# Second operands laid out by half fields, and the two half products added before the row sums

## The diff under test

The batch goes in four quarters of 256 samples. The second operand of most steps is a "quad": four fields of which 32 features each stand on the 128 partitions, the lower halves in one tile and the upper halves in another. A step holds, for the two fields of a moving pair, both halves against one quad. The two half products can be added elementwise, and the sum of the two goes through one row sum in place of two. That addition is done for 44 of the 112 quad groups: 7 each in the second and third quarters on VectorE, and the last 2 of the third with all 28 of the fourth on GpSimd. The others send both halves through the row sums. The quads are written from the pairs by DMAs that ScalarE issues, 8 for each quad. Pairs inside one quad go as before, in "inner" groups. Products lie in six buffers of a group each; all the matmuls of the steps are of 256 columns. The first eight loads of the matrices wait for gathers, and the head weights are made ahead of the first transposes.

```diff
+QUADS = FIELDS // 4
+SPLIT = EMB // 2
...
+QUAD_ORDER = tuple(range(QUADS - 1, -1, -1))
+WIDTH = 256
+PIECES = BATCH // WIDTH
+TILES_A_PIECE = WIDTH // P
...
+QUAD_STEPS = [[("quad", _m, _q)] for _at, _m in enumerate(PAIR_ORDER) for _q in QUAD_ORDER[:_at // 2]]
+INNER_STEPS = []
+for _half in (QUAD_ORDER[0:4], QUAD_ORDER[4:8]):
+    _twos = (_half[1::-1], _half[3:1:-1])
+    INNER_STEPS += [[("full", 2 * q, 2 * q + 1) for q in two] for two in _twos]
+    INNER_STEPS += [[("lone", 2 * q, 2 * q + 1) for q in two] for two in _twos]
+GROUP_STEPS = 2
+QUAD_GROUPS = len(QUAD_STEPS) // GROUP_STEPS
+_quads = [("quads", k) for k in range(QUAD_GROUPS)]
+_inners = [("inners", k) for k in range(len(INNER_STEPS) // GROUP_STEPS)]
+GROUP_ORDER = _quads[:6] + _inners[:2] + _quads[6:26] + _inners[2:] + _quads[26:]
+GROUPS = len(GROUP_ORDER)
+def group_steps(g):
+    kind, k = GROUP_ORDER[g]
+    return (QUAD_STEPS if kind == "quads" else INNER_STEPS)[GROUP_STEPS * k:GROUP_STEPS * (k + 1)]
...
+POOL_FOLDS_FROM = 94
+FOLDED_BY = {}
+for _piece in range(PIECES):
+    for _g, (_kind, _k) in enumerate(GROUP_ORDER):
+        if _kind == "quads":
+            if GROUPS * _piece + _g >= POOL_FOLDS_FROM:
+                FOLDED_BY[_piece, _g] = "pool"
+            elif _piece > 0 and _k % 4 == 0:
+                FOLDED_BY[_piece, _g] = "dve"
...
+LAGS = {None: 3, "dve": 4, "pool": 6}
+BATCHES = [(piece, (g, g + 1)) for piece in range(PIECES) for g in range(0, GROUPS, 2)]
+BATCH_END = [GROUP_END[piece, groups[-1]] for piece, groups in BATCHES]
...
+GROUP_BUFFERS = 6
+GROUP_COLS = GROUP_STEPS * BANK_COLS
...
+        gathered = sb("gathered", [P, GATHER_CELLS, TILES_A_PIECE, P])
+        pairs_sb = sb("pairs_sb", [P, 2, FPAIRS, WIDTH])
+        quads_sb = sb("quads_sb", [P, 2, QUADS, 2, WIDTH])
...
+        products = sb("products", [P, GROUP_BUFFERS, GROUP_COLS])
...
+        def quad_products(piece, g):
+            return products[:, buffer_of(piece, g), :].rearrange("p (d i c w) -> p d i c w", d=2, i=GROUP_STEPS, c=2)
+        def quad_tile(piece, g, part, block):
+            first = part * BANK_COLS + block * WIDTH
+            return products[:, buffer_of(piece, g), first:first + WIDTH]
...
+        def both_parts(piece, g):
+            return [products[:, buffer_of(piece, g), BANK_COLS * part:BANK_COLS * (part + 1)] for part in range(2)]
+        def sums_bank(tile):
+            return row_sums[:, tile // (ROW_TILES - 1), 0:WIDTH]
...
+            load_kernels(0)
+            for load in range(1, KERNEL_SLOTS):
+                sp.wait_ge(pair_gathered[load - 1], 16 * 2 * TILES_A_PIECE)
                 load_kernels(load)
...
+            for piece, g in FOLDS["pool"]:
+                first, second = both_parts(piece, g)
+                pool.wait_ge(product_ready, GROUP_END[piece, g] + 1)
+                nc.gpsimd.tensor_tensor(first, first, second, ALU.add).then_inc(group_folded["pool"], 1)
...
+                if pairs[0] % 2 == 0 and pairs[-1] > 1:
+                    act.wait_ge(take_copied, k + 1)
+                    for q in reversed(range(max(pairs[0] // 2, 1), pairs[-1] // 2 + 1)):
+                        for field in range(4):
+                            for part in range(2):
+                                row = EMB * (field % 2) + SPLIT * part
+                                nc.scalar.dma_start(quads_sb[SPLIT * field:SPLIT * (field + 1), home, q, part, :],
+                                                    pairs_sb[row:row + SPLIT, home, 2 * q + field // 2, :]
+                                                    ).then_inc(quad_ready[q], 16)
...
+            def fold(piece, g):
+                first, second = both_parts(piece, g)
+                dve.wait_ge(product_ready, GROUP_END[piece, g] + 1)
+                nc.vector.tensor_tensor(first, first, second, ALU.add).then_inc(group_folded["dve"], 1)
...
+                if kind == "quad":
+                    dve.wait_ge(quad_ready[n], 16 * 8 * (piece + 1))
+                    second = quads_sb[:, home, n, :, :].unsqueeze(2)
+                    nc.vector.tensor_tensor(quad_products(piece, g)[:, :, i, :, :], inner[:, :, :, :],
+                                            second.to_broadcast([P, 2, 2, WIDTH]), ALU.mult
+                                            ).then_inc(product_ready, 1)
...
+                if i == 0 and g > 0 and FOLDED_BY.get((piece, g - 1)) == "dve":
+                    fold(piece, g - 1)
...
+            def reduce_quads(piece, g):
+                _, k = GROUP_ORDER[g]
+                tile, position = k // POSITIONS, k % POSITIONS
+                columns = quad_selector[:, 28 - 4 * position:60 - 4 * position]
+                by = FOLDED_BY.get((piece, g))
+                if by:
+                    pe.wait_ge(group_folded[by], FOLDS[by].index((piece, g)) + 1)
+                if tile < ROW_TILES - 1 and position == 0 and ROW_TILES * piece + tile > 0:
+                    pe.wait_ge(sums_copied, (ROW_TILES - 1) * piece + tile)
+                parts = 1 if by else 2
+                for part in range(parts):
+                    for s in range(4):
+                        last = matmul(sums_bank(tile)[32 * s:32 * s + 32, :], columns, quad_tile(piece, g, part, s),
+                                      start=tile < ROW_TILES - 1 and position == 0 and part == 0,
+                                      stop=part == parts - 1 and (position == POSITIONS - 1 or k == QUAD_GROUPS - 1),
+                                      tile_position=(0, 32 * s))
+                return last
...
+            pe.wait_ge(head_inputs_loaded, 16 * 4)
+            make_head_weights(0, 0)
+            make_head_weights(1, 1)
             pe.wait_ge(identity_loaded, 16)
             take(0)
             make_head_bias()
...
+                for i in range(2):
+                    kind, m, n = units[i % len(units)]
+                    at = STEP_COLS * (k % STEPS_A_LOAD) + P * i
                     for chunk in range(2):
                         rows = slice(EMB * chunk, EMB * (chunk + 1))
                         moving_pair = n if kind == "lone" and chunk == 1 else m
-                        last = matmul(bank_pair(FILL_OF_STEP[k])[:, chunk, width * i:width * (i + 1)],
+                        last = matmul(bank_pair(FILL_OF_STEP[k])[:, chunk, WIDTH * i:WIDTH * (i + 1)],
                                       kernels[rows, load % KERNEL_SLOTS, at:at + P],
-                                      fields[rows, moving_pair, cols], start=True, stop=True,
+                                      pairs_sb[rows, piece % 2, moving_pair, :], start=True, stop=True,
                                       tile_position=(EMB * chunk, 0))
```

More of the change, by code:

```diff
@@ new lines @@
+GROUP_STEPS = 2
[7 more added lines that the diff above has]
+    return (QUAD_STEPS if kind == "quads" else INNER_STEPS)[GROUP_STEPS * k:GROUP_STEPS * (k + 1)]
+PIECE_STEPS = [(g, i, units) for g in range(GROUPS) for i, units in enumerate(group_steps(g))]
@@ new lines @@
+STEPS = [(piece, *step) for piece in range(PIECES) for step in PIECE_STEPS]
+GROUP_END = {(step[0], step[1]): k for k, step in enumerate(STEPS)}
+POSITIONS = 8
+ROW_TILES = 4
+ROWS = ROW_TILES * P
+INNER_ROW = 4 * (QUAD_GROUPS - (ROW_TILES - 1) * POSITIONS)
+INNER_TILES = [(k, i) for k, units in enumerate(INNER_STEPS) for i in range(4 if units[0][0] == "full" else 2)]
+INNER_SERIAL = {tile: d for d, tile in enumerate(INNER_TILES)}
+DENSE_ROW = INNER_ROW + 2 * (len(INNER_TILES) // 4)
+DENSE_ROWS = 32 - DENSE_ROW
@@ L51, with quad_row, inner_row @@
+def quad_row(k, block, n):
+    return k // POSITIONS * P + 32 * block + 4 * (k % POSITIONS) + n
+def inner_row(tile, parity):
+    d = INNER_SERIAL[tile]
+    return (ROW_TILES - 1) * P + 32 * (d % 4) + INNER_ROW + 2 * (d // 4) + parity
+STEP_COLS = 2 * P
+STEPS_A_LOAD = 2
+LOAD_COLS = STEPS_A_LOAD * STEP_COLS
+LOADS_A_PIECE = len(PIECE_STEPS) // STEPS_A_LOAD
+LOADS = PIECES * LOADS_A_PIECE
 KERNEL_SLOTS = 8
-GATHER_SLOTS = 8
+GATHER_CELLS = 16
 BANK_PAIRS = 3
 BANK_COLS = 2 * HALF
[L57 to L65, removed]
@@ L69 @@
[L69 to L81, removed]
@@ L82 @@
-REDUCE_AFTER = {}
[L83 to L99, removed]
+POOL_FOLDS_FROM = 94
@@ new lines @@
+FOLDED_BY = {}
[6 more added lines that the diff above has]
+                FOLDED_BY[_piece, _g] = "dve"
+FOLDS = {engine: [group for group, by in FOLDED_BY.items() if by == engine] for engine in ("dve", "pool")}
+LAGS = {None: 3, "dve": 4, "pool": 6}
+BATCHES = [(piece, (g, g + 1)) for piece in range(PIECES) for g in range(0, GROUPS, 2)]
@@ new lines, with buffer_of, batch_that_frees @@
+BATCH_END = [GROUP_END[piece, groups[-1]] for piece, groups in BATCHES]
+REDUCE_AFTER = {}
+_after = 0
+for _b, (_piece, _groups) in enumerate(BATCHES):
+    _after = max(_after, BATCH_END[_b] + max(LAGS[FOLDED_BY.get((_piece, g))] for g in _groups))
+    REDUCE_AFTER.setdefault(min(_after, len(STEPS) - 1), []).append(_b)
+GROUP_BUFFERS = 6
```

(169 more changed lines are left out.)

185 lines of the change are left out of this document (56 added, 129 removed).

## The computation

```python
e = jnp.stack([tbl_0[ids[:, 0]], tbl_1[ids[:, 1]], ..., tbl_31[ids[:, 31]]], axis=1)
rows, cols = np.triu_indices(num_fields, k=1)
p = feat_emb[:, rows, :]
q = feat_emb[:, cols, :]
pij = jnp.einsum('bpe,dpe,bpd->bp', p, kernel, q)
z = pij @ W.T + b
h = jnp.concatenate([z, dense_ctx], axis=1)
h = jnp.maximum(h @ W_top1 + b_top1, 0.0)
h = jnp.maximum(h @ W_top2 + b_top2, 0.0)
y = h @ W_top3
```

## The kernel as it stood

| | |
|---|---|
| median of 3 runs | 461.46 us (460.73 to 462.01) |
| the profiled execution, its own time | 459.14 us |
| its span | 457.2 us |
| PE busy | 430.1 us, 94% of the span |
| DVE busy | 303.4 us, 66% |
| POOL busy | 241.9 us, 53% |
| ACT busy | 34.3 us, 8% |
| chain that ended last | PE 76%, POOL 15%, issue 5%, DMA 2%, DVE 1% |

### One profiled run, no edit

How to read it: one execution, slowest core, us unless ns; L and a number is a source line. 1 busy time by engine, 2 the same in 40 slices (tenths; PEclk the granted TensorE clock), 3 DMA queues, 4 the chain that set the end, 5 groups by cost and what they waited for, 6 DMA issues and landing times.

```text
span 457.2 us, 7737 instructions
## 1 busy us (share of the span) xinstructions
PE 430.1 (94%) x3312; PEld 222.1 (49%) x3312; DVE 303.4 (66%) x286; ACT 34.3 (8%) x55; POOL 241.9 (53%) x260
## 2 busy tenths in 40 slices
PE   0887999799999999999999999999999999999997
PEld 0545566577667767676633333333333333334443
DVE  0037566588878787888778878878788788870000
ACT  1020010000010000000100000000100000001213
POOL 5777777777567777777777777777400000000000
PEclk9999899999999999999999999999999999999999
DMA  7524343344434444445432222322211100000000
GB/s 260 127 52 120 77 115 99 84 124 127 121 98 121 107 129 109 123 119 128 113 72 73 72 50 72 77 71 75 61 47 51 42 23 1 1 0 0 1 0 0
DMA packets 24053, 35.94 MB, mean 79 GB/s; under 512 B 6322, under 2 KB 7090, under 8 KB 24020
## 3 DMA queue, kind: packets, MB, share of 16 engines
q1 hardware_dynamic: 15828, 27.05, 19.8%
q0 software_dynamic: 8192, 8.40, 9.9%
HBM read 35.43 MB, written 0.00 MB: 78 GB/s over the span
## 4 chain that ended last, share of the span: by engine, by line
PE 76%; POOL 15%; issue 5%; DMA 2%; DVE 1%; ACT 0%; DVEq 0%
PE banks L627 42%; PE row_sums L553 22%; POOL gathered L348 15%; PE banks L576 6%; PE banks L587 3%; PE banks L532 3%; DMA gathered<-in_tbl,ids_sb 2%; DMA ids_sb<-in_ids 0%; DVE products L461 0%; PE banks L599 0%; DVE products L467 0%; DVE products L469 0%; ACT fields L394 0%; DVEq L188 0%; DVE fields L478 0%
## 5 line engine op out<-in xcount | busy, mean ns | idle before, releaser
L348 POOL DMA_INDIRECT gathered<-in_tbl,ids_sb x256 | 241.7, 944 | 84.1 <-issue 75.0
L627 PE MATMUL banks<-fields,kernels 64*128 64x256 f32 (+1 forms) x1536 | 244.5, 460 | 4.5 <-DVE products L461 2.4
L627 PEld LDWEIGHTS banks<-fields,kernels 64*128 64x128 f32 x1536 | 140.4, 187 | 105.7 <-DVE products L455 40.7
L455 DVE TENSOR_TENSOR products<-banks,fields 128x1024 f32<-128x1024 f32 (+1 forms) x128 | 144.4, 1183 | 35.9 <-PE banks L627 35.9
L461 DVE TENSOR_TENSOR products<-banks,fields 128x1024 f32<-128x1024 f32 x116 | 134.8, 1215 | 50.0 <-PE banks L627 49.9
L553 PE MATMUL row_sums<-products,selector 128*32 128x256 f32 (+1 forms) x1488 | 120.3, 456 | 0.0
L553 PEld LDWEIGHTS row_sums<-products,selector 128*32 128x32 f32 x1488 | 42.1, 110 | 64.9 <-issue 32.0
L532 PE MATMUL banks<-identity_sb,gathered 128*128 128x128 f32 x128 | 19.9, 286 | 19.5 <-DMA gathered<-in_tbl,ids_sb 19.5
L363 ACT ACTIVATE fields<-banks 128x1024 f32<-128x1024 f32 (+1 forms) x25 | 17.8, 717 | 245.3 <-PE banks L532 245.3
L532 PEld LDWEIGHTS banks<-identity_sb,gathered 128*128 128x128 f32 x128 | 13.7, 142 | 31.4 <-issue 16.4
L576 PE MATMUL banks<-sums,w_head 128*128 128x512 f32 x64 | 27.9, 594 | 0.0
(11 more groups left out here) (18 smaller groups left out, 21.9 us busy)
## 6 DMA issues: line engine op xcount, KB each, us to landing
kernels<-in_kernel_stream SPq DMA_DIRECT2D x96, 256.0 KB, 2.7
gathered<-in_tbl,ids_sb POOLq DMA_INDIRECT x256
fields<-in_w_top SPq DMA_DIRECT2D x1, 512.0 KB, 3.7
fields<-in_w_rows SPq DMA_DIRECT2D x1, 512.0 KB, 4.6
w_top_sb<-in_w_top SPq DMA_DIRECT2D x1, 512.0 KB
ids_sb<-in_ids SPq DMA_DIRECT2D x1, 128.0 KB, 2.1
identity_sb<-in_identity SPq DMA_DIRECT2D x1, 64.0 KB, 4.2
sums<-in_dense_t SPq DMA_DIRECT2D x4, 16.0 KB
```

The costliest lines, as they stand in the source:

```text
L348: nc.gpsimd.indirect_dma_start(gathered[:, slot, t, EMB * odd:EMB * (odd + 1)], None, tables[field], bass.IndirectOffsetOnAxis(ap=ids_sb[: ...
L455: nc.vector.tensor_tensor(made, inner[:, 0, :, :], second, ALU.mult).then_inc(product_ready, 1)
L627: last = matmul(bank_pair(FILL_OF_STEP[k])[:, chunk, width * i:width * (i + 1)], kernels[rows, load % KERNEL_SLOTS, at:at + P], fields[row ...
```

## Forecast, written ahead of the run

TensorE bounds from about 90 us, VectorE in the last quarter. Savings of 13 us there and 6.8 us from VectorE's adds, less 5, 3 and 1 us, leave 11 us: 450 us, range 441 to 460.

## Measured

Change in run time: +2.0%.

The median after the change is 470.49 us (469.39 to 471.70), beside 461.13 us before: 1.0203 times the time before, 95% interval 1.0185 to 1.0221. That is 2.0% slower, where 450 us (441 to 460) was forecast. The profiled span grew from 457.2 to 467.5 us.

A forecast was written before the change was run, and what follows sets the result against it.

The forecast's parts named there:

- The quads' DMAs at the quarter starts: At each quarter's start, the DMAs that lay out the quads were to cost 1 us.
- The row sums: On TensorE behind the first quarter, 44 row-sum sets at 0.485 us go, 21 us of work, not all coming through.
- The adds on GpSimd: In the last quarter, an add under 2.43 us hides; at 2.87 us nothing is gained there; estimate 2.25 us.
- the limit of the last quarter: TensorE's group of two steps falls from 2.87 to 2.39 us, below VectorE's 2.43; 30 groups save at most 13 us.
- The first quarter: It stays bound by gathers about 1.2 us apart; its coarser steps start later, but its total is the same.
- The way to the other side: A GpSimd add of 3.3 us: 30 take 99 us against TensorE's 86, ending near 468 us; slower 0.09.

## Looking back

### Why the prediction was wrong

The forecast was 450 us: 21 us of row sums taken off TensorE by adding half products, less some 9 us that were to be lost where VectorE sets the pace and in pauses, less 1 us for the DMAs that lay out the quads. Measured were 470.5 us, against 461.1 before. The main cause lies at the start of each of the three later quarters. There ScalarE copies four transposed pairs out of PSUM, issues the 16 DMAs of their quads in about 10 us (0.61 us the median of all 224), and only then copies the next four pairs. Until that copy these pairs occupy one of the three pairs of PSUM banks that TensorE fills, so TensorE stands still for about 8 us, and behind the pause it runs at the lower clock for a while.

With the first copy of each quarter started eight steps earlier, the same DMAs on the same queue and no adds, the kernel took 454.7 us in place of 487.3: 25.8 us of TensorE's waits for copies went and 7.3 us of its busy time. In sum, the adds brought 16.8 us (470.5 us with them, 487.3 without), and all else in the change cost 26.2 us (487.3 against 461.1 before), where the forecast had 1 us.

- **The quads' DMAs at the quarter starts: the step that failed.** They were given 1 us, and no hold of the engine that issues them. The runs showed a hold of ScalarE of 10 us and a pause of TensorE of 8 us at each of three starts, 33 us with the slow clock behind them in the kernel without adds. Not all of the 33 us is the hold: with the DMAs issued by SyncE, also without adds, 20.4 us came back (467.0 us), and then the landing of the quads came last, with TensorE waiting 9.9 us for VectorE's products. Only the earlier start took both away. ScalarE's busy share, 8% before and after, says nothing of this, since issuing DMAs is not in that figure.
- The Trainium skill's "Perfetto Trace Analysis", section "What 'DMA-bound' means", lists an issuing engine whose track is solid with DMA slices as a limit of its own, apart from the data's movement. The trace agrees: 16 slices of 32 KB, one right behind the other, in 10.18 us.
- **The row sums: right.** 44 row-sum sets at 0.485 us, 21 us of TensorE's work, were to go. TensorE's row sums fell by 18.3 us, at part lower clock, and 16.8 us reached the end, more than the 12 us or so that the forecast let through. With the pauses gone it was less: 36 adds brought 10.2 us of 17.5.
- **The adds on GpSimd: right, and priced only by a bound.** They hide under the 2.43 us that VectorE needs for a group of two steps, it was said. The trace has 2.364 us each, and no engine waited for them in the kernel after the change. VectorE was named as the limit of the last quarter, and it ran 22 products without a pause there, in 25.63 us, 2.33 us for two; TensorE was busy 74.8 of 75 us beside it, so the two ran level.
- The Trainium skill's "GPSIMD Engine Reference", section 3.1, gives 4497 ns for an add of 2048 elements. Half of that, the estimate of 2.25 us, lies 5% below the 2.364 us of the trace.
- **The clock was left out.** All prices were read from stretches at or near the full clock, 2.4 GHz. After a pause of 7.94 us the next 16 matmul records took 3.78 us in place of 2.00, and the granted clock from 120 to 150 us averaged 0.83 of full.
- **The first quarter: nearly right.** It was to take the same time in total: the second quarter began at 127.4 us against 125.5.
- **The way to the other side was the wrong one.** An add of 3.3 us on GpSimd was named. The loss came from the quarter starts.
- **A second limit was not seen, though the rate was quoted.** At 25 gathers in 30 us, 256 of them last over 300 us; GpSimd's adds can begin only at about 331 us. In the kernel after the change this hid behind the pause of the fourth quarter. With the DMAs issued by SyncE and the adds kept it showed: TensorE waited 7 us there for adds, and the time was 461.7 us, no better than before. With the copies early and GpSimd's adds begun later, the kernel took 444.5 us, 3.7% faster than before.

Left open: with early copies and no adds the kernel is 6.5 us faster than the one before (454.7 against 461.1), with the same number of matmul columns. In the profiled runs its second quarter starts 2.5 us later and is 1.2 us shorter, and its third and fourth are 5.7 us shorter together; no run took that apart. Nor was the early copy tried with GpSimd's adds from where the change puts them.

### What to carry to other kernels

Count the DMA issues that a change puts on a compute engine's queue, and ask what stands behind them in program order: the busy share of the engine does not show them. Ask also what a late copy keeps occupied; here it was the PSUM banks that TensorE had to fill next. When the first wait is taken away, look for the next one on the same stretch before expecting all of the gain: behind ScalarE's issues stood the landing of the quads, and at the fourth quarter's start GpSimd's gathers too. The best mend of those tried was not another queue (467.0 us without adds) but an earlier start (454.7 us).

### What the runs showed of the hardware

- A DMA of 32 partitions x 1 KB within SBUF held ScalarE's queue for 0.61 us (median of 224; 0.51 to 1.98), and on SyncE's queue for 0.59 us (median; 32 of them in a row took 20.2 us at one quarter start and 21.8 us at another, 0.63 and 0.68 us each).
- GpSimd issued one indirect gather of 128 rows every 1.25 us (0.944 us, then 0.30 us without one). The last of 256 began at 325.3 us in the kernel before, at 321.6 to 321.8 us in three kernels with quads and without adds, though their spans ran from 452.7 to 486.6 us, and at 329.8 to 333.7 us in four with adds; no run shows why.
- GpSimd's add of two 128 x 1024 float32 tiles took 2.337 to 2.382 us. VectorE's products beside it stayed at 1.216 us, as without it.
- An add of two SBUF tiles on VectorE took 1.215 us, as long as a product with one operand in PSUM. Products in a row start closer than that, 22 of them in 25.63 us or 1.165 us each, so their records overlap.
